# The first unit's keys in a bank of their own, its norm by halves, and the MLP tiles of two batches in another order

**Profiler page.** One profiled execution on the slowest core, in us unless ns is written; L12 is line 12 of the kernel. 1 busy time (PEld: TensorE's weight loads), 2 busy tenths in 40 slices (PEclk: granted clock), 3 DMA queues, 4 the chain that ended last, 5 costly groups with the idle time before them and its releaser, 6 DMA issues.

```text
span 850.4 us, 18223 instructions
## 1 busy us (share of the span) xinstructions
PE 812.4 (96%) x6128; PEld 727.0 (85%) x6128; DVE 598.8 (70%) x1169; ACT 534.3 (63%) x1235; POOL 375.0 (44%) x607
## 2 busy tenths in 40 slices
PE   5788988899999999999999999999999999999998
PEld 5567877688899999999999898999999999998898
DVE  5877766566776777676776878776776767778754
ACT  4556465645776667667676777767676666667631
POOL 3443312745454445335436654543454444436520
PEclk9999999999999999999999999999999999999999
DMA  5520000100010101001030100110020001001000
GB/s 174 200 77 25 2 2 14 50 25 1 14 50 14 39 13 52 25 12 40 21 111 15 51 25 14 39 50 27 13 59 17 25 12 49 26 14 43 8 26 25
DMA packets 18073, 31.89 MB, mean 38 GB/s; under 512 B 2513, under 2 KB 6098, under 8 KB 17746
## 3 DMA queue, kind: packets, MB, share of 16 engines
q1 hardware_dynamic: 17138, 26.77, 10.2%
q10 hardware_dynamic: 864, 4.19, 1.3%
HBM read 29.91 MB, written 1.05 MB: 36 GB/s over the span
## 4 chain that ended last, share of the span: by engine, by line
PE 82%; DVE 9%; ACT 4%; issue 3%; POOL 1%; DMA 0%; ACTq 0%; DVEq 0%; POOLq 0%
PE ps_proj L1498 17%; PE ps_proj L1499 16%; PE ps_proj L1500 16%; PE ps_trans L1523 6%; PE ps_score L1498 4%; PE ps_score L1500 4%; PE ps_score L1499 4%; PE ps_ctx L1498 3%; PE ps_ctx L1499 3%; PE ps_ctx L1500 3%; DVE shift L1176 3%; PE ps_score L1611 1%; PE ps_score L1623 1%; ACT e L799 1%; PE ps_ctx L1645 1%
## 5 line engine op out<-in xcount | busy, mean ns | idle before, releaser
L558 POOL TENSOR_SCALAR probs<-probs,rden 128x257 f32<-128x257 f32 x256 | 120.7, 486 | 301.0 <-DVE rden L1075 300.1
L963 ACT ACTIVATE pt_hi<-ps_trans 128x512 fp32r<-128x512 f32 x128 | 76.7, 599 | 72.2 <-PE ps_trans L1523 71.7
L743 ACT ACTIVATE probs<-ps_score,nmax 128x257 f32<-128x257 f32 x256 | 118.4, 472 | 1.3 <-issue 0.8
L1436 DVE TENSOR_TENSOR pt_lo<-ps_trans,pt_hi 128x512 fp32r<-128x512 f32 x128 | 88.2, 689 | 28.9 <-ACT pt_hi L963 27.7
L529 POOL TENSOR_TENSOR w_lo<-w_raw,w_hi 128x512 fp32r<-128x512 f32 x72 | 97.3, 1359 | 19.0 <-ACT w_hi L704 19.0
L1262 DVE SCALAR_TENSOR_TENSOR kt_lo<-ps_proj,cols,kt_hi 128x512 fp32r<-128x512 f32 x64 | 48.0, 751 | 57.2 <-ACT kt_hi L839 57.2
L1069 DVE TENSOR_REDUCE nmax<-ps_score 128x2 f32<-128x514 f32 x128 | 86.7, 678 | 0.0
L1262 DVE SCALAR_TENSOR_TENSOR qt_lo<-ps_proj,cols,qt_hi 128x512 fp32r<-128x512 f32 x64 | 48.1, 751 | 53.4 <-ACT qt_hi L839 53.3
L1498 PE MATMUL ps_proj<-ht_hi,w_lo 128*128 128x512 f32 (+1 forms) x192 | 79.7, 415 | 1.7 <-DVE ht_lo L1131 1.1
L839 ACT ACTIVATE kt_hi<-ps_proj,cols 128x512 fp32r<-128x512 f32 x64 | 44.2, 690 | 56.6 <-PE ps_proj L1500 53.6
L839 ACT ACTIVATE qt_hi<-ps_proj,cols 128x512 fp32r<-128x512 f32 x64 | 44.1, 690 | 54.8 <-PE ps_proj L1500 45.4
(11 more groups left out here) (197 smaller groups left out, 2558.2 us busy)
## 6 DMA issues: line engine op xcount, KB each, us to landing
w_raw<-in_weights SPq DMA_DIRECT2D x86, 256.0 KB, 2.7
x_sb<-in_x SPq DMA_DIRECT2D x4, 256.0 KB, 3.1
ct_raw<-in_ctxt SPq DMA_DIRECT2D x4, 256.0 KB, 3.6
vrow<-in_vrows ACTq DMA_DIRECT2D x1, 1024.0 KB, 4.7
vtmp<-in_vrows ACTq DMA_DIRECT2D x1, 1024.0 KB, 7.7
vrow<-in_vrows ACTq DMA_DIRECT2D x1, 768.0 KB, 3.7
xn<-in_vrows ACTq DMA_DIRECT2D x1, 768.0 KB, 5.8
rows<-in_rows SPq DMA_DIRECT2D x1, 640.0 KB, 5.6
```

What stands on the lines that cost most here:

```text
L558: last = nc.gpsimd.tensor_scalar(e, e, rden[:, slot, c:c + 1], 1.0, ALU.mult, ALU.mult)
L743: last = nc.scalar.activation(probs[:, slot, c, 0:KEYS1], score_banks(n, KEYS1)[:, c, :], ACT.Exp, bias=nmax[:, slot, c:c + 1], accum_out= ...
L963: nc.scalar.activation(pt_hi[:, n % 2, :], ps_trans[:, :], ACT.Copy).then_inc(A1.pt_hi, 1)
L1436: nc.vector.tensor_tensor(pt_lo[:, n % 2, :], ps_trans[:, :], pt_hi[:, n % 2, :].bitcast(f32), ALU.subtract).then_inc(A1.pt_lo, 1)
```

**Timings so far.**

| what | value |
|---|---|
| time, median of 3 (lowest to highest) | 849.87 us (848.05 to 852.08) |
| profiled execution: its own time / its span | 852.22 us / 850.4 us |
| TensorE busy | 812.4 us, 96% |
| VectorE busy | 598.8 us, 70% |
| ScalarE busy | 534.3 us, 63% |
| GpSimd busy | 375.0 us, 44% |
| mean granted TensorE clock | 0.996 |

**Task.**

```python
# layer 0: 16 heads of 16 columns, MLP of 1024 columns
x = layer_norm(hidden, ln1_w, ln1_b)
q, k, v = x @ q_w + q_b, ctx @ k_w + k_b, ctx @ v_w + v_b      # by heads
scores = where(mask, einsum('bhqd,bhkd->bhqk', q, k) / 4, min)
out = einsum('bhqk,bhkd->bhqd', softmax(scores), v) @ cproj_w + cproj_b
hidden = out + hidden
y = gelu(layer_norm(hidden, ln2_w, ln2_b) @ fc_w + fc_b) @ proj_w + proj_b
x = hidden + y
# layer 1: two cross attentions over the same ctx, 16 heads of 128 columns
# with one learned key and value, and an MLP of 1024 columns
```

**Patch.** For unit 0 the keys are projected into `ps_ctx`, a bank of their own, with a semaphore of their own, and the first norm's high and low parts are made for each half of the columns separately. For the batches 0 and 1 the fc2 tiles come in another place: half 0 where half 1 stood, half 1 one step later where half 0 stood. In the steps 7, 8, 11 and 12 the scores of unit n+2 are issued inside the MLP tiles (behind the first fc1 tile, or in the middle of fc2's half 0), and VectorE's maxima of that unit come behind the first GELU high part, or ahead of the addition of half 0.

```diff
--- before.py
+++ after.py
@@ -199,6 +199,7 @@
         w_hi_ready, w_lo_ready = sem("w_hi_ready"), sem("w_lo_ready")
         consts_ready, cols_scaled, mask_ready = sem("consts_ready"), sem("cols_scaled"), sem("mask_ready")
 
+        early_keys, early_hi, early_lo = sem("early_keys"), sem("early_hi"), sem("early_lo")
         waited, slots_cleared, mask_cleared = sem("waited"), sem("slots_cleared"), sem("mask_cleared")
         ct_hi_ready, ct_lo_ready = sem("ct_hi_ready"), sem("ct_lo_ready")
 
@@ -353,6 +354,10 @@
             b = begun(n, phase)
             return b if b else None
 
+        def scored_ahead(n):
+
+            return n + 2 < NU and (begun(n, 7) is not None or begun(n, 8) is not None)
+
         def tile_order():
 
             order = [("ln0", 0), ("kq", 0), ("v", 0, 0), ("kq", 1), ("v", 0, 1)]
@@ -361,8 +366,8 @@
                     order.append(("kq", n + 2))
                 if n == NU:
                     break
-                if (b := begun(n, 8)) is not None:
-                    order.append(("fc2", b, 0))
+                if (b := begun(n, 9)) is not None:
+                    order.append(("fc2", b, 1))
                 if (b := later(n, -3)) is not None:
                     order.append(("v", b, 0))
                 if (b := begun(n, 6)) is not None:
@@ -370,7 +375,7 @@
                 if (b := begun(n, 7)) is not None:
                     order.append(("ln1", b))
                 if (b := begun(n, 8)) is not None:
-                    order.append(("fc2", b, 1))
+                    order.append(("fc2", b, 0))
                 if (b := begun(n, 5)) is not None:
                     order.append(("ct", b))
                 if (b := later(n, -3)) is not None:
@@ -444,6 +449,9 @@
 
         def turn_bank(s):
             return other_bank() if s == 4 else kq_bank()
+
+        def keys0_bank(u):
+            return halves(TILE[("kq", u)])[:, 0, :] if u else ps_ctx[:, 0:S]
 
         def halves(k):
             return ps_proj[:, k % 2, :].rearrange("p (c t) -> p c t", c=2)
@@ -780,16 +788,28 @@
                 for c in range(DC):
                     nc.scalar.activation(xn_batch(b)[:, c, :], halves(k)[:, c, :], ACT.Identity,
                                          scale=col(name + "_w", c), bias=col(name + "_b", c)).then_inc(L.h32, 1)
+                    if (s, b) == (0, 0):
+                        act.wait_ge(L.h32, c + 1)
+                        nc.scalar.activation(ht_hi[:, c, 0:S], xn_batch(0)[:, c, :], ACT.Copy)\
+                            .then_inc(L.hi if c else early_hi, 1)
+                if (s, b) == (0, 0):
+                    return
                 act.wait_ge(L.h32, 2 * (b + 1))
                 nc.scalar.activation(ht_hi[:, :, b * S:(b + 1) * S], xn_batch(b), ACT.Copy).then_inc(L.hi, 1)
 
             def kq0_hi(u):
 
                 k, slot = TILE[("kq", u)], u % 3
-                act.wait_ge(A0.tile, k + 1)
-                for dst, part, name in ((k0_hi, 0, "k0"), (q0_hi, 1, "q0")):
-                    nc.scalar.activation(dst[:, slot, :], halves(k)[:, part, :], ACT.Identity,
-                                         bias=col(name, u % NGROUP)).then_inc(A0.kq_hi, 1)
+                if u == 0:
+                    act.wait_ge(early_keys, 1)
+                else:
+                    act.wait_ge(A0.tile, k + 1)
+                nc.scalar.activation(k0_hi[:, slot, :], keys0_bank(u), ACT.Identity,
+                                     bias=col("k0", u % NGROUP)).then_inc(A0.kq_hi, 1)
+                if u == 0:
+                    act.wait_ge(A0.tile, k + 1)
+                nc.scalar.activation(q0_hi[:, slot, :], halves(k)[:, 1, :], ACT.Identity,
+                                     bias=col("q0", u % NGROUP)).then_inc(A0.kq_hi, 1)
 
             def exps0(u):
 
@@ -1127,6 +1147,12 @@
             def first_norm_lo(s, b):
 
                 L, tok = LN[s], slice(b * S, (b + 1) * S)
+                if (s, b) == (0, 0):
+                    for c, hi, lo in ((0, early_hi, early_lo), (1, L.hi, L.lo)):
+                        dve.wait_ge(hi, 1)
+                        nc.vector.tensor_tensor(ht_lo[:, c, tok], xn_batch(b)[:, c, :], ht_hi[:, c, tok].bitcast(f32),
+                                                ALU.subtract).then_inc(lo, 1)
+                    return
                 dve.wait_ge(L.hi, b + 1)
                 nc.vector.tensor_tensor(ht_lo[:, :, tok], xn_batch(b), ht_hi[:, :, tok].bitcast(f32),
                                         ALU.subtract).then_inc(L.lo, 1)
@@ -1159,9 +1185,13 @@
 
                 k, slot = TILE[("kq", u)], u % 3
                 g = u % NGROUP
-                dve.wait_ge(A0.kq_hi, 2 * u + 2)
+                if u:
+                    dve.wait_ge(A0.kq_hi, 2 * u + 2)
                 for hi, lo, part, bias in ((k0_hi, k0_lo, 0, k0_lo_bias[:, g:g + 1]), (q0_hi, q0_lo, 1, col("q0", g))):
-                    nc.vector.scalar_tensor_tensor(out=lo[:, slot, :], in0=halves(k)[:, part, :],
+                    if u == 0:
+                        dve.wait_ge(A0.kq_hi, part + 1)
+                    nc.vector.scalar_tensor_tensor(out=lo[:, slot, :],
+                                                   in0=halves(k)[:, 1, :] if part else keys0_bank(u),
                                                    scalar=bias, in1=hi[:, slot, :].bitcast(f32),
                                                    op0=ALU.add, op1=ALU.subtract).then_inc(A0.kq_lo, 1)
 
@@ -1295,7 +1325,7 @@
             values0(0, 1)
             context_lo(1)
             for n in range(STEPS):
-                if n + 1 < NU:
+                if n + 1 < NU and not scored_ahead(n - 1):
                     tops(n + 1)
                 if 1 < n < NU:
                     contexts0(n - 2)
@@ -1309,9 +1339,8 @@
                     statistics(0, b)
                 if n == NU:
                     break
-                if (b := begun(n, 8)) is not None:
-                    second_added(b, 0)
                 if (b := begun(n, 9)) is not None:
+                    second_added(b, 1)
                     statistics(2, b)
                 if (b := later(n, -3)) is not None:
                     values0(b, 0)
@@ -1339,8 +1368,12 @@
                         contexts0(n - 1)
                     for i in range(NB_FC1):
                         gelu_hi(b, i)
+                        if i == 0 and scored_ahead(n):
+                            tops(n + 2)
                 if (b := begun(n, 8)) is not None:
-                    second_added(b, 1)
+                    if scored_ahead(n):
+                        tops(n + 2)
+                    second_added(b, 0)
             last = B - 1
             contexts0(NU - 1)
             for part in (kt_hi, kt_lo):
@@ -1585,15 +1618,19 @@
                 else:
                     pe.wait_ge(w_lo_ready, KQ0_UNIT[g] + 1)
                 for part, moving in ((0, CT), (1, HT)):
-                    if part:
+                    if part and u:
                         pe.wait_ge(LN[0].lo, b + 1)
                     for c in range(DC):
+                        if part and u == 0:
+                            pe.wait_ge(LN[0].lo if c else early_lo, 1)
                         o = g * UNIT + part * D + c * P
-                        last = mm3(halves(k)[:, part, :], both(W, ALLP, slice(o, o + P)),
+                        last = mm3(halves(k)[:, 1, :] if part else keys0_bank(u), both(W, ALLP, slice(o, o + P)),
                                    both(moving, ALLP, c, tokens(b)), c == 0, part == 1 and c == DC - 1)
                     if part == 0:
                         pe.wait_ge(mask_ready, 1)
-                        pe.matmul(halves(k)[:, 0, :], mask_slot[:, :], mask_row[:, tokens(b)], start=False, stop=True)
+                        masked = pe.matmul(keys0_bank(u), mask_slot[:, :], mask_row[:, tokens(b)], start=False, stop=True)
+                        if u == 0:
+                            masked.then_inc(early_keys, 1)
                 last.then_inc(A0.tile, 1)
 
             def head_rows(j):
@@ -1689,7 +1726,7 @@
                                    both(HT, ALLP, c, tokens(b)), c == 0, c == DC - 1)
                 last.then_inc(A0.tile, 1)
 
-            def first_fc2(b, t):
+            def first_fc2(b, t, between=None):
 
                 k, nf = TILE[("fc2", b, t)], F // P
                 claim(k)
@@ -1701,6 +1738,8 @@
                     g_of = [g[:, 0, t * P:(t + 1) * P] for g in gelu_parts(b, f)]
                     last = mm3(halves(k)[:, 0, :], g_of,
                                both(F0, ALLP, slice(o, o + D)), f == 0, f == nf - 1)
+                    if f == nf // 2 - 1 and between is not None:
+                        scores0(between)
                 last.then_inc(A0.tile, 1)
 
             def keys_and_queries(bank, w, j, half):
@@ -1889,8 +1928,8 @@
                     kq0(n + 2)
                 if n == NU:
                     continue
-                if (b := begun(n, 8)) is not None:
```

(7 more changed lines are left out.)

**Forecast.** TensorE's order of work was taken to set the end of the first attention stage, so closed idle gaps shorten the run. 1.0 + 1.6 + 0.6 = 3.2 us takes 849.9 to 846.7 us, range 844.0 to 849.8.

**Effect.** Change in run time: -0.45%.

The changed kernel takes 846.19 us (median of 20 runs, 844.96 to 847.75) where the kernel before takes 849.56 us (20 runs, 848.05 to 852.08). The ratio is 0.9955 with a 95% interval of 0.9945 to 0.9965: 3.4 us, or 0.4 to 0.5%, faster.

A forecast was written before the change was run, and what follows sets the result against it.

The forecast's parts named there:

- 1.0 us at the start: First attention stage, unit 0: scores estimated 1.5 us earlier, of which 1.0 us survives later waits.
- 2.2 us around the MLP tiles: First two batches' MLP: 1.6 us from the second MLP's waits plus 0.6 us from a later wait for maxima.
- the 0.63 us wait for maxima: One unit after the second batch's MLP: this wait goes because an MLP tile now covers it, counted as 0.6 us.
- the gap just closes on the last GELU low part: Second MLP's first half: low part about 1.5 us later, about 2.4 us of work ahead; 1.6 of 1.9 us gained.
- the forecast of 0.8 us per batch: Waits before the second MLP's first half in both batches, 0.93 us counted each: together 1.6 of 1.9 us gained.
- 1.2 us for the halves: First norm by halves: high and low part 0.3 us less each, three query products (0.6 us) under the second half.
- 0.3 us for the keys: Start, unit 0: the key pair leaves the tail before the scores, within the 1.5 us estimate; no separate size stated.
- The waits said to stay: First attention stage: its other waits, beyond those at the start and around the MLP, stay; no gain counted.

**Why the prediction was right, and where steps of it missed.**

The prediction was 846.7 us, from 1.0 us at the start and 2.2 us around the MLP tiles. The measured time is 846.19 us against 849.56 us, ratio 0.9955 (0.9945 to 0.9965).

**The main cause** is idle time of TensorE around the MLP of the first two batches, which the new order of the fc2 tiles together with the earlier scores and maxima removes. With that part of the change alone the kernel took 848.08 us against 850.38 us (ratio 0.9976, 0.9964 to 0.9988). The rest is the shorter start, alone 848.87 us (ratio 0.9983, 0.9970 to 0.9997). The two add up, within their intervals, to the whole. A higher clock is not the source: the mean granted clock of the changed kernel's runs was 0.994 to 0.998, mostly 0.994 and 0.996, and that of the kernel before, beside the experiments, mostly 0.996 and 0.998 (of the first 18 us the granted clock does not tell, see below).

**The cause of the larger part is the pair, not either move.** With the fc2 tiles moved but the scores left outside the MLP tiles the kernel took 852.20 us (ratio 1.0026, 1.0011 to 1.0041): the keyed scores then waited 1.8 us for maxima, twice. With the scores moved inside and the fc2 tiles left it took 853.32 us (ratio 1.0038, 1.0025 to 1.0051): fc2's first half then waited 2.24 us for the last GELU low part, twice, where it had waited 0.93 us. The early scores make good an order in which no tile covers the maxima, and the later fc2 makes good a GELU chain that the maxima delay.

**The sum around the MLP (2.2 us forecast).** From unit 7's keyed scores to unit 15's scores TensorE took 67.26 us with the start alone changed (75.67 to 142.93) and 65.02 us with both parts (75.36 to 140.38): 2.24 us. Unit 7's to unit 9's keyed scores took 23.99 and 23.20 us in these two, unit 11's to unit 13's 23.97 and 22.51 us. So it splits into 0.79 us around each batch's MLP and 1.46 less 0.79, or 0.67 us, in the unit after the second batch's MLP, where the 0.63 us wait for maxima is gone as foretold. A second pair of executions, both with the start as before, agrees: 67.65 us before and 65.38 us with the MLP part alone, 2.27 us.

**The step that missed around the MLP.** The prediction said that the gap before fc2 just closes on the last GELU low part, which comes about 1.5 us later, behind about 2.4 us of work that now stands ahead. The low part came 1.0 us later, reckoned from unit 7's keyed scores (its end 12.2 us behind them before, 13.2 us after), the work ahead takes 2.1 us (94.81 to 96.92 us before), and the low part no longer holds anything. What holds TensorE now is a wait that was not foreseen: VectorE makes the context `c` behind the maxima and the last GELU high part, and the next unit's contexts wait 0.48 us for it in each batch. A second thing was not counted either: before, TensorE reached the third fc1 tile 0.26 us too early (84.50 to 84.88 us, 0.38 us instead of 0.12) and waited for the first tile's GELU, which ends at about 84.8 us; after, unit 8's scores stand behind the first fc1 tile instead of the fourth and cover it.

By the distances of starts the account closes. Before, fc2's first product starts 1.21 us behind the product ahead of it (90.55 to 91.76 us) instead of 0.12, which is 1.09 us lost. After, the contexts start 0.76 us behind the last keyed-score product (87.01 to 87.77 us) where they took 0.24 before, which is 0.52 us lost. 1.09 and 0.26 less 0.52 is 0.83 us per batch, against the 0.79 measured; the listed gaps alone, 0.92 less 0.48, give 0.44. So the forecast of 0.8 us per batch was met by luck: the gap that it counted was worth more than its listed length, another closed with it, and a new one opened.

**The start (1.5 us earlier scores, 1.0 us of it to survive).** Counted from the first transpose of each execution, the scores start 1.30 us earlier (1.18 us on the clock of the profile): 0.59 us from the halves and 0.71 us from the keys' bank, by the kernel with the halves alone. The forecast had them the other way round, 1.2 us for the halves (0.3 for the high part, 0.3 for the low part, 0.6 for three products) and so 0.3 us for the keys. The term that failed is the high and low part: a half of them took 0.42 and 0.43 us, not half of 0.64 and 0.70, and the last low part ends only 0.04 us earlier (3.56 us behind the first transpose instead of 3.60). The three products gave their 0.60 us. Ahead of the scores the keys' eviction and low part had cost more than was counted: from the last query product to the scores it took 2.33 us before and 1.63 us after. Two errors cancel here in part.

How much survives is less sure than its sum suggests. The times say 1.5 us for the start alone, with 1.0 us inside the interval (0.3 to 2.6 us). Between the changed kernel and the one with only the MLP part, which take about as long from unit 0's scores to unit 7's keyed scores (62.69 and 62.49 us), unit 7's keyed scores start 1.03 us apart (75.36 and 76.39 us). But this is one pair: the executions whose start was as before lie anywhere from 76.39 to 79.49 us at that point.

The keys need a bank of their own for this, as their eviction otherwise waits for the queries to be written. The Trainium skill, "PSUM — Partial Sum Buffer", section "PSUM bank collisions raise a hardware error", says that two engines may not touch one bank and partition at once, so that waits go by bank and not by address. No run here lets such a pair meet; what the traces show is the keys' eviction starting at 10.89 us from its own bank, ahead of the last query product at 11.04 us, and at 11.44 us, behind the last query product, in the kernel that has the halves and leaves the keys in the shared bank.

**The waits said to stay did stay**: 1.24 us at unit 11's keyed scores, and 0.27, 0.52, 0.58, 0.87 and 0.69 us from unit 15's scores on, in the kernel with the start alone as in the changed one. The execution of before has 1.59 us instead of 1.24, and so has the one with the MLP part alone. Those 0.36 us follow no edit of the kernels run here (a norm on VectorE waited 1.24 instead of 0.88 us for GpSimd's `rstd`), and their cause stays open.

```profile
120.11 0.39 PE L1623 MATMUL ps_score<-q_hi,k_hi 32*128 32x256 f32 x4 [1.59 <-DVE shift L1176]
```

**Why the profiles said 6.2 us.** The profiled execution of before (852.22 us) was slower than all 20 runs beside it. The changed kernel's lead comes in four stretches:

- 1.2 us lie ahead of unit 0's scores.
- 3.0 us arise up to unit 3's keyed scores, 32.43 us from unit 0's scores instead of 35.39. With the MLP part alone, whose start is as before, it took 32.22 us, so they belong to the execution. Most is the clock, which in before stayed at its slower level until 18.2 us and fell again from 42 to 46 us. Part is a wait of 0.98 us for the context `c` at 42.10 us, which the kernel with the halves alone also had (0.99 us at 39.99 us) at a granted clock of 1.00.
- 2.6 us arise from unit 7's keyed scores to unit 15's scores: the 2.2 us of the MLP part and the 0.36 us just named.
- 0.6 us are lost again behind unit 15's scores (703.82 us to the end instead of 703.26), where the changed kernel's clock fell to 0.50 from 150 to 152 us and that of before stayed at 1.00.

```profile
42.10 1.92 PE L1645 MATMUL ps_ctx<-e,v 128*32 128x256 f32 x16 [0.98 <-DVE c L1198]
```

Of the 6.2 us, 3.0 and 0.4 less 0.6, or 2.8 us, are the execution's, which leaves the 3.4 us that was measured.

The clock's early rise needs no part of the change. Of the four executions with the start as before, and no transposes added, two were at the faster level by unit 0's scores at 13.9 us (the MLP part alone, and the scores moved inside alone) and two only at 17.7 and 18.2 us. The kernel with 12 added transposes gained 2 us at 22 us in its one trace and nothing that can be measured at the end (ratio 0.9998, 0.9986 to 1.0010).

**What to carry to other kernels.**

Where two engines take turns, look at what stands ahead of each wait on both: a tile moved later closes its own wait and uncovers another, so price the two moves together and each alone. A gap read from a profile is closed only down to the next producer in line, and its listed length can understate it (0.93 us listed, 1.09 us by the distances of starts); after naming what ends a wait, ask what the same engine will be asked for next. And before a lead between two single traces is put down to a change, compare both with a third kernel that has the same start: here 2.8 of 6.2 us belonged to the execution and not to the kernel.

**What the runs showed of the hardware.**

TensorE's slower level came behind waits, but not behind every wait. In the first 30 us it was granted less behind a wait of 1.70 us for exponentials (in five-microsecond windows of the changed kernel, 0.80 and then 0.52), and all eight executions show such a fall between 20 and 35 us:

```profile
20.00:25.00 5.00, 2.33 (x43) 0.80 0.44 121
25.00:30.00 5.00, 5.00 (x39) 0.52 0.33 100
```

In the two losing kernels, with only the fc2 tiles or only the scores moved, it was granted 0.60 and 0.68 behind waits of 1.82 and 2.24 us in the middle of the stage, once each, though each wait occurs twice; before and after show 1.00 there. The two batches of one execution tell the clock's part from the idle time's. With the fc2 tiles moved alone, the MLP of the first batch cost 2.25 us more than before (26.26 us against 24.01, unit 7's to unit 9's keyed scores) with the fall, and that of the second 0.04 us more (24.02 against 23.98, unit 11's to unit 13's) without it; 0.67 us of the difference is the 0.63 us wait that only the second batch loses. That leaves an estimated 1.5 us for the clock. With the scores moved alone it was 1.04 us more in the first batch without a fall and 1.80 us in the second with one, an estimated 1.4 us for the clock by the same sum. This is how a move that costs 1.3 us of idle time can cost more.

The changed kernel's own second fall, to 0.50 from 150 to 152 us, stands behind waits of only 0.58, 0.87 and 0.69 us; the kernel before has the same waits there and stayed at 1.00.

The times mostly go with the clock. In runs whose mean granted clock was 0.996 the kernel before took 850.39 us (24 runs), the start alone 848.01 us (5 runs); at 0.998 the kernel before took 849.60 us (9 runs), the MLP part alone 846.88 us (7 runs) and the start alone 846.47 us (2 runs). The changed kernel took 847.3 us in its 8 runs at 0.994, 846.1 us in 9 at 0.996 and 845.3 us in 3 at 0.998. In these a step of 0.002 goes with 0.8 to 1.5 us, a quarter to nearly half of the whole effect. The halves alone are an exception, 849.3 us in 6 runs at 0.996 and 849.9 us in 3 at 0.998.

The granted clock does not tell of the first stretch: it reads 1.00 from 10 to 15 us in the kernel before, where 256-column products follow each other in 0.21 us and so at 1.2 GHz (256 / 0.21), while later ones take 0.12 us, the 2.4 GHz level with its small gap. There the distance of the products is the measure to read. The Trainium skill, "TensorE: Matmul & The Clock Gate", section "What's actually happening", has the slow level as the default that activity releases, which agrees with the 12 transposes: products came to 0.12 us at 11.6 us with them, earlier than in the four executions without them and with the start as before (13.9 us or sooner in two, 17.7 and 18.2 us in the others).
